# ScalarE takes 24 evictions of transposed probabilities and the high part of W1 in the ramp of a transformer megakernel

## The edit

Only the ramp is rewritten; loop and tail stay as they are. ScalarE evicts `pt_ps` for all 16 heads of batch 0 and for the heads 0, 2, 4, ... 14 of batch 1 (24 in all), and VectorE keeps the others. ScalarE also makes the high part of W1 (8 pieces), between its work for `k:0` and `c2`; VectorE makes the low part alone, piece by piece behind it. The ramp's lists of all engines stand in a new order: among other moves, TensorE does `c1` ahead of `q:0` and `c3` behind the scores of the second head, ScalarE issues the loads `w_1` first and `w_c` only after `trp:0`, and SyncE issues the first two bias loads at once.

```diff
     "SP": [
-        "rows0 l_cols:0 l_xin:0 l_xin:1 l_bias:0.0 l_bias:0.1 l_rows:0 sq0:0 l_mask:0 sk0:0 sq1:0 l_bias:0.2",
+        "l_bias:0.0 l_bias:0.1 l_cols:0 rows0 l_bias:0.2 l_cols:1 l_xin:0 l_xin:1 sq0:0 sk0:0 l_rows:0 sk1:0",
...
     "PE": [
-        "ada ada2 trp:0 q:0 c1 k:0 c2 b1 v:0 c3 next:0.0 next:0.1 next:0.2 turn:0.0 turn:0.1 next:0.3",
-        "next:0.4 turn:0.2 trp:1 turn:0.3 next:0.5 turn:0.4 next:0.6 next:0.7 q:1 turn:0.5 next:0.8 turn:0.6",
+        "ada ada2 trp:0 c1 q:0 k:0 c2 b1 v:0 next:0.0 next:0.1 c3 next:0.2 turn:0.0 next:0.3 next:0.4",
+        "turn:0.1 next:0.5 turn:0.2 turn:0.3 trp:1 next:0.6 turn:0.4 pv0:0 next:0.7 turn:0.5 next:0.8 q:1",
...
     "ACT": [
-        "w_c w_1 trp:0 q:0 c1 k:0 c2 next:0.0 next:0.1 next:0.2 next:0.3 trp:1 next:0.4 next:0.5 next:0.6",
-        "next:0.7 q:1 next:0.8 next:0.9 k:1 next:0.10 next:0.11 next:0.12 w_o next:0.13 next:0.14 next:0.15",
-        "rb:0 w_2 next:1.0 next:1.1 next:1.2 next:1.3 w_mlp tr2:0 trp:2 next:1.4 next:1.5 f1:0 w_ad q:2 f3:0",
+        "w_1 trp:0 w_c c1 q:0 k:0 w1h w_o c2 next:0.0 next:0.1 turn:0.0 next:0.2 turn:0.1 next:0.3 turn:0.2",
+        "next:0.4 turn:0.3 trp:1 turn:0.4 next:0.5 next:0.6 turn:0.5 next:0.7 q:1 turn:0.6 next:0.8 turn:0.7",
+        "next:0.9 k:1 turn:0.8 next:0.10 turn:0.9 next:0.11 turn:0.10 next:0.12 turn:0.11 next:0.13 turn:0.12",
+        "next:0.14 turn:0.13 next:0.15 turn:0.14 turn:0.15 rb:0 next:1.0 turn:1.0 next:1.1 next:1.2 next:1.3",
+        "turn:1.2 w_2 tr2:0 trp:2 next:1.4 next:1.5 f1:0 turn:1.4 q:2 f3:0 next:1.6 next:1.7 k:2 turn:1.6",
...
     "DVE": [
-        "lnp:0 cc np:0 split_qkv trp:0 c0 q:0 lnp:1 k:0 split_w1 c3 vpad:0 next:0.0 next:0.1 next:0.2",
-        "turn:0.0 np:1 turn:0.1 next:0.3 turn:0.2 next:0.4 turn:0.3 trp:1 next:0.5 turn:0.4 next:0.6 next:0.7",
+        "lnp:0 cc np:0 split_qkv trp:0 c0 q:0 k:0 split_w1 lnp:1 vpad:0 next:0.0 next:0.1 next:0.2 next:0.3",
+        "next:0.4 np:1 next:0.5 trp:1 next:0.6 next:0.7 next:0.8 q:1 next:0.9 next:0.10 next:0.11 k:1",
+        "next:0.12 c3 next:0.13 next:0.14 lnp:2 next:0.15 rinv:0 next:1.0 next:1.1 rb:0 next:1.2 vpad:1 wo:0",
+        "turn:1.1 next:1.3 next:1.4 n2:0 np:2 turn:1.3 tr2:0 next:1.5 trp:2 q:2 next:1.6 next:1.7 turn:1.5",
...
                     if isinstance(b, int) and b == 0:
-                        pe.wait_ge(s["split"], 23)
+                        pe.wait_ge(s["split"], 15)
...
+            def w1_high():
+
+                act.wait_ge(s["w_1"], 4 * DMA)
+                for c, tile_ in enumerate(w1_in):
+                    for k in range(DT):
+                        line(w1[0][:, k, c * D:(c + 1) * D], tile_[:, k, :], ACT.Identity, 0.0,
+                             vec[:, VG2 + k:VG2 + k + 1], "w1_high")
+
+            def evacuate(batch, h):
+                at(act, "turned", batch, h + 1)
+                at(act, "pv_done", batch, QUADS * (h // QUADS - 1))
+                act.activation(probsT[:, h % (2 * QUADS)], pt_ps[:], ACT.Copy).then_inc(s["turned_sb"], 1)
...
-            drive(act, "ACT", stages, {"next": softmax}, {"next": EXP_LEAD})
+            drive(act, "ACT", stages, {"next": softmax, "turn": evacuate}, {"next": EXP_LEAD})
...
             def split_w1():
-
-                dve.wait_ge(s["w_1"], 4 * DMA)
                 for c, tile_ in enumerate(w1_in):
                     cut = slice(c * D, (c + 1) * D)
                     for k in range(DT):
-                        dve.tensor_scalar(w1[0][:, k, cut], tile_[:, k, :], vec[:, VG2 + k:VG2 + k + 1], None, ALU.mult)\
-                            .then_inc(s["split"], 1)
-                        pro_split[0] += 1
-                        dve.wait_ge(s["split"], pro_split[0])
+                        dve.wait_ge(s["w1_high"], DT * c + k + 1)
                         dve.scalar_tensor_tensor(out=w1[1][:, k, cut], in0=tile_[:, k, :],
                                                  scalar=vec[:, VG2 + k:VG2 + k + 1],
                                                  in1=w1[0][:, k, cut].bitcast(F32), op0=ALU.mult, op1=ALU.subtract)\
                             .then_inc(s["split"], 1)
-                        pro_split[0] += 1
```

More of the change, by code:

```diff
@@ L403, in build @@
         end_ps = bank("end_ps", [P, 2, S])
-        names = """settled w_cond w_cond2 w_vec w_qk w_v w_1 split w_rows w_o w_2 w_gb w_io w_ad w_ln w_c1 w_c2 w_c3 w_id
+        names = """settled w_cond w_cond2 w_vec w_qk w_v w_1 w1_high split w_rows w_o w_2 w_gb w_io w_ad w_ln w_c1 w_c2 w_c3 w_id
         consts_v consts_p zeroed
@@ L1059, in _ @@
                 tr4=tr4, u1=lambda b: silu(b, 0), u2=lambda b: silu(b, 1), win=win, down=down, exp=exp_,
-                c1=c1, c2=c2,
+                c1=c1, c2=c2, w1h=w1_high,
                 w_c=weights_c, w_1=weights_1, w_o=weights_o, w_2=weights_2, w_mlp=weights_mlp, w_ad=weights_ad)
-            drive(act, "ACT", stages, {"next": softmax}, {"next": EXP_LEAD})
+            drive(act, "ACT", stages, {"next": softmax, "turn": evacuate}, {"next": EXP_LEAD})
         @block.vector
```

## The program it belongs to

```python
emb = jax.nn.silu(_sin_emb(timestep)) @ W_ada + b_ada
scale, shift = jnp.split(emb[:, None, :], 2, axis=-1)
x = _ln(src) * (1.0 + scale) + shift
q, k, v = (heads(x @ W + b) for W, b in ((Wq, bq), (Wk, bk), (Wv, bv)))   # 16 heads of 16
scores = jnp.einsum('bhqd,bhkd->bhqk', q / math.sqrt(HEAD_DIM), k)
scores = scores + attention_bias                       # (16, 16, 256, 256) f32 from HBM
scores = jnp.where(src_mask, -jnp.inf, scores)
probs = jax.nn.softmax(scores, axis=-1)
ctx = jnp.einsum('bhqk,bhkd->bhqd', probs, v)
x = x + (ctx @ Wo + bo)
h = _ln(x) * g2 + beta2
ff = _gelu2(h @ W1 + b1) @ W2 + b2
return x + ff
```

## Baseline

| | before |
|---|---|
| time, median of 3 (range) | 1044.25 us (1043.79 to 1044.47) |
| profiled execution, its own time | 1038.81 us |
| its span | 1036.8 us |
| busy share of the span: PE, DVE, ACT, POOL | 93%, 75%, 72%, 62% |

### Its profile

One profiled execution on the slowest core, in us unless ns is written; L12 is line 12 of the kernel. 1 busy time (PEld: TensorE's weight loads), 2 busy tenths in 40 slices (PEclk: granted clock), 3 DMA queues, 4 the chain that ended last, 5 costly groups with the idle time before them and its releaser, 6 DMA issues.

```text
span 1036.8 us, 24585 instructions
## 1 busy us (share of the span) xinstructions
PE 964.7 (93%) x6556; PEld 824.1 (79%) x6556; DVE 772.7 (75%) x2331; ACT 744.8 (72%) x1790; POOL 641.4 (62%) x630
## 2 busy tenths in 40 slices
PE   4888999999999999999999999999999999999954
PEld 3866898788888888788888878888888878888742
DVE  5786677887878787887878797887878788785332
ACT  2265868697886969698886969698796969795521
POOL 2666747866667586666757676666757676651232
PEclk9699999999999999999999999999999999999975
DMA  7689646647455455646455554645545554631100
GB/s 224 163 233 295 197 127 156 193 137 188 159 142 180 139 170 148 189 135 184 156 142 167 161 176 128 208 132 162 175 134 168 164 177 131 204 91 57 47 13 10
DMA packets 162426, 159.62 MB, mean 154 GB/s; under 512 B 22284, under 2 KB 155316, under 8 KB 162388
## 3 DMA queue, kind: packets, MB, share of 16 engines
q1 hardware_dynamic: 156468, 152.87, 50.7%
q10 hardware_dynamic: 5920, 6.29, 2.0%
HBM read 121.27 MB, written 4.24 MB: 121 GB/s over the span
## 4 chain that ended last, share of the span: by engine, by line
issue 31%; POOL 27%; PE 16%; SPq 6%; DMA 5%; DVE 1%; POOLq 1%; ACT 1%; DVEq 0%; ACTq 0%
POOL bias L1365 20%; SPq L493 6%; PE mid_ps L772 4%; DMA bias<-in_fside 4%; PE mid_ps L633 2%; PE end_ps L633 2%; PE mid_ps L640 2%; POOL k_lo L1373 1%; POOL x1T_lo L1378 1%; PE pt_ps L628 1%; PE ctx_ps L717 1%; POOL resid L1386 1%; POOL rsp L1369 1%; POOLq L278 1%; POOL x L1420 1%
## 5 line engine op out<-in xcount | busy, mean ns | idle before, releaser
L1365 POOL TENSOR_TENSOR bias<-bias,mask_add 128x512 f32<-128x512 f32 x256 | 332.0, 1318 | 27.1 <-DMA bias<-in_fside 24.9
L976 ACT ACTIVATE probs<-bias,nmax 128x256 f32<-128x256 f32 x512 | 255.0, 500 | 75.1 <-DVE nmax L1186 74.0
L1186 DVE CUSTOM_DVE_ANT_0 bias<-sc_ps,bias 128x256 f32<-128x256 f32 x512 | 191.3, 417 | 50.0 <-PE sc_ps L699 41.9
L1192 DVE COPY probsT<-pt_ps 128x512 f32<-128x512 f32 x256 | 175.5, 686 | 49.4 <-PE pt_ps L628 48.4
L628 PE MATMUL pt_ps<-ident,probs 128*128 128x128 f32 x1024 | 158.6, 278 | 13.3 <-ACT probs L976 7.0
L628 PEld LDWEIGHTS pt_ps<-ident,probs 128*128 128x128 f32 x1024 | 122.5, 143 | 38.9 <-issue 15.9
L918 ACT ACT_TABLE_LOAD x95 | 121.9, 1283 | 9.6 <-DVE u L1310 6.0
L699 PE MATMUL sc_ps<-k_pad,q_stack 128*128 128x256 f32 x512 | 119.0, 329 | 3.0 <-DVE nmax L1186 2.2
L772 PE MATMUL mid_ps<-woe,hT 128*128 128x256 f32 x512 | 120.8, 379 | 0.9 <-ACT hT L918 0.9
L633 PE MATMUL mid_ps<-x3T,wi 128*128 128x256 f32 x512 | 120.8, 380 | 0.4 <-ACT hT L918 0.4
L772 PE MATMUL mid_ps<-w,hT 128*128 128x256 f32 x512 | 119.7, 381 | 0.5 <-ACT hT L918 0.5
(11 more groups left out here) (183 smaller groups left out, 1906.7 us busy)
## 6 DMA issues: line engine op xcount, KB each, us to landing
bias<-in_fside SPq DMA_DIRECT2D x128, 512.0 KB, 4.0
wi<-in_Wi SPq DMA_DIRECT2D x16, 1024.0 KB, 7.4
woe<-in_Woe SPq DMA_DIRECT2D x16, 1024.0 KB, 5.5
q_stack<-q_hi SPq DMA_DIRECT2D x64, 128.0 KB, 3.2
q_stack<-q_lo SPq DMA_DIRECT2D x64, 128.0 KB, 3.5
k_pad<-k_hi SPq DMA_DIRECT2D x128, 64.0 KB, 2.6
k_pad<-k_lo SPq DMA_DIRECT2D x128, 64.0 KB, 2.6
x_in<-in_x SPq DMA_DIRECT2D x16, 256.0 KB, 2.8
```

The source lines that it names most:

```text
L976: act.activation(probs[:, h % 4, t, :], bias[:, h // 2 % RING, h % 2, t, :], ACT.Exp, bias=nmax[:, h % 4, t:t + 1], scale=-1.0, accum_out= ...
L1186: dve.tensor_tensor_reduce(b, sc_ps[h % 2][:, t, :], b, -1.0, BIG, ALU.add, ALU.min, nmax[:, h % 4, t:t + 1]).then_inc(s["maxed"], 1)
L1192: dve.tensor_copy(probsT[:, h % (2 * QUADS)], pt_ps[:]).then_inc(s["turned_sb"], 1)
L1365: pool.tensor_tensor(b, b, mask_add[:], ALU.add).then_inc(s["masked"], 1)
```

## Measured

The kernel now needs 4.5% more time.

The changed kernel takes 1090.66 us (median of 4, 1084.8 to 1091.92), the kernel before 1044.02 us beside it (median of 4). The ratio is 1.0451 with a 95% interval of 1.0418 to 1.0484: slower by 47 us. The profiled execution took 1089.41 us, its span is 1087.4 us; that of the kernel before took 1038.81 us, some 5 us under its median, so the two spans differ by 50.6 us.

The account below looks back on a forecast made before the run. TensorE was taken as full from about 100 us, VectorE as tightest in the ramp once attention runs. Gains of 3 + 2.5 + 0.5 = 6 us were to bring 1044.25 to 1038 us, range 1030 to 1046.

Parts of the forecast that it names:

- Loop and tail keep their length: From about 100 us on TensorE is full, 58.70 of 60 us, so loop and tail were to take no less time.
- The 6 us that the ramp was to give: Ramp: 3 us in batch 0, 2.5 in batch 1 and 0.5 before the first scores, 6 us won in all.
- Batch 0, forecast 3 us won: Batch 0's sixteen heads: VectorE loses 16 evictions, 11 us; the stretch falls from 31.7 to about 28.5 us.
- ScalarE as the new limit: Batch 0: ScalarE's 26 us for sixteen heads plus some 2.6 for batch 1's projections, with no slack left.
- The start, forecast 0.5 us won: Before the first scores: `c3`'s 4.1 us moved, VectorE spared eight pieces, Q held back some 3 us; net 0.5 us won.
- the delay of `c1`: Start of the ramp: `c1` ahead of `q:0` with weights issued late may hold Q back by some 3 us.
- Batch 1, forecast 2.5 us won: Batch 1: VectorE loses eight evictions, 5.5 us, while TensorE waits for it between 80 and 95 us; 2.5 us credited.
- The strongest way to slower: Ramp: `c1`'s late weights cost over 4 us and ScalarE's exponentials wait behind evictions; then 1048 us; slower had chance 0.17.

## Review

### Why the prediction was wrong

It forecast 1038 us, 6 us faster; the kernel takes 1090.66 us, 4.5% slower.

- **The main cause is a step that it did not have: where VectorE's loop begins in its program.** The change took 48 instructions out of VectorE's ramp, so the unchanged loop of 292 instructions begins at instruction 574 of its program and not at 622. From there it touches, by the count that fits all five places run, four blocks of 8 KB (128 instructions, the estimate above) and not three. In each batch five blocks are fetched anew, and the jump back to the loop's start waits some 3.4 us on VectorE while TensorE, the full engine, runs dry (for 2.1 us in the batch looked at). With 48 empty instructions (waits on a semaphore long reached) put back ahead of the loop, and all of the change kept, the kernel took 1040.73 us beside 1038.92 for the kernel before (ratio 1.0001, interval 0.9968 to 1.0034). With 80 empty instructions put into the kernel before, and nothing of the change, that kernel took 1092.81 us (ratio 1.0475); in its profile 51.4 us of the loss lie in the loop, and 10.9 ahead of it, which the loop's place does not explain. Moved by 128 empty instructions, a whole block, the changed kernel stayed slow (1093.57 us, one run); moved by 36 and by 92 it was fast (1043.5 and 1040.26 us, one run each).
- **"Loop and tail keep their length" failed.** The source of the loop was the same, its time was not: 63.3 us a batch in place of 58.9 over eleven batches, 49.0 of the 50.6 us of span. The reason given was that TensorE is full from 100 us on; from 260 to 900 us it is now busy for 595.37 us of 640, where it was busy for 628.79. The waits at the jump back are 37.7 us of that (11 x 3.4); the other 11 us, 1 us a batch, were not isolated. The trace shows two candidates. Just behind each wait VectorE stands 1.06 to 1.68 us more for ScalarE's next exponential, 12.2 us in ten batches where such waits come to 1.7 us in the kernel before. And TensorE's granted clock falls to 0.50 six times in the loop (mean 0.99 from 260 to 900 us), where the kernel before has 1.00; there the two other kernels with the wait at the jump back have 0.98 and 0.99, the three without it that were made from the changed one 1.00. The tail kept its length (0.7 us shorter).
- **The 6 us that the ramp was to give did not come either.** With the loop back in place the kernel stands at between -0.3% and +0.3% of the kernel before, which shuts out a gain of 6 us (0.6%) for that kernel. Its ramp is some 4 us slower than the changed kernel's, though (first batch done at 84.63 us, not 80.67). The changed kernel's own profile shows no gain either: at its fourth batch it is 2.3 us behind the kernel before (250.60 and 248.29 us), and the tail gives 0.7 us back. The pieces, from the trace:
  - Batch 0, forecast 3 us won: from the third head's first bias addition to the end of the last eviction the fourteen heads take 27.1 us where they took 29.8 (52.01 to 79.11 us, and 48.71 to 78.50). The 2.7 us are there, and with them ScalarE as the new limit, 18.39 of 20 us busy from 60 to 80 us. From the first head on it is 0.3 us (31.4 us in place of 31.7), as the next point tells.
  - The start, forecast 0.5 us won: lost. `c1` ahead of `q:0` waited 2.91 us for its weights, which ScalarE now asks for late, and the first bias addition came at 47.71 us in place of 46.82. Moving `c3` behind two heads did not remove it: VectorE waited 2.85 us for the third head's scores, which came at 52.01 in place of 48.71. The forecast had counted the delay of `c1` and not the one behind `c3`.
  - TensorE's clock: 0.52 from 20 to 30 us where the kernel before had 0.83. The 32 small matmuls of `c2` took 6.84 us in place of 3.64. In the run with the loop back in place, `c3` too ran at a low clock (0.50 from 40 to 50 us and 0.53 from 50 to 60 us), and took 6.84 us in place of the changed kernel's 3.73. The forecast took its durations from rows at the kernel before's clock.
  - Batch 1, forecast 2.5 us won: lost. Batch 1's write of `ctxT` came at 134.96 us in place of 131.48, although batch 0's was 0.40 us early. VectorE had room (11.23 of 20 us busy from 80 to 100, where it had 14.69), and TensorE did no more for it: 14.77 us busy at a clock of 0.83, where it had 15.91 at 0.91. GpSimd waited 8.2 us for bias loads from 80 to 135 us and 6.7 before the change, so the loads may be what holds this stretch; that was not isolated.
- **The strongest way to slower was named as the late weights of `c1`, with 1048 us.** The late weights came true, at 2.91 us; the time did not come from them.

The block is told from the runs: the packets of the queue that fetches around the jump back (queue 14) are of 8 KB (0.62 MB in 76), and moving the loop by 128 instructions leaves it slow while moving it by 36, 48 or 92 makes it fast. The loop's length, 18.7 KB by the estimate of 64 bytes (292 x 64), is the same at all five places, so the length alone does not decide; "how many blocks does it touch" fits all five and the positions of the fetches in the trace. Why four blocks are fetched anew in every batch and three are not, no run isolates.

### What to carry to other kernels

Compare the loop's period before and after a change even where the diff touches only what stands ahead of the loop, and look for a wait put down to "issue" on the first instruction of the body together with a count of instruction fetches that grows with the iterations: 76 against 21 here. If both are there, shift the loop by a few dozen empty instructions in an idle stretch of that engine before you judge the change; here 36, 48 and 92 all brought back 47 to 50 us. The count alone does not say which engine's loop it is; the wait at the start of the body does. The count of instructions ahead of a loop is part of the change, 48 of them here, so two versions of a ramp can be compared only when the loop's place is good in both.

### What the hardware showed that was not expected

- A loop of 292 instructions on VectorE costs 4.4 us more per iteration (63.3 against 58.9 us) at two of five places tried, 574 and 702 instructions into the program, and nothing at 610, 622 and 666.
- The fetch that starts at 375.5 us, before the body ends at 378.1, does not save the jump back: the wait ends, at 381.48 us, only after one more that starts at 379.5 us and takes 0.31 us.
- Queue 8 fetched 17 packets of 16 KB (0.28 MB) in both kernels. Queue 14 seems to serve other engines than VectorE as well: an estimate from the trace of the kernel before gives VectorE 1206 different instructions (4407 recorded less 11 more passes of 291), some 9 blocks of 128 (again by the estimate), and the queue fetched 21.
- Empty waits cost little where VectorE idled: 48 instructions of them behind W1's low parts left the next VectorE instruction that waited for TensorE at 44.30 us where it stood at 44.07. 128 of them outlast the idle time: the same instruction came at 47.18 us.
